# Attention 2 in 64x64 tiles, earlier bias rows, a third head buffer, and new orders in an eight-core Flamingo block

### What is the reference?

```python
x = x + tanh(g_xattn[0]) * L0_xattn(_layernorm(x), ctx_512, ctx_512)   # attention 1
x = x + tanh(g_ffn[0])   * L0_ffn(_layernorm(x), ...)                  # gated feed-forward, ternary weights
x = x + tanh(g_xattn[1]) * L1_xattn(_layernorm(x), ctx_512, ...)       # attention 2, 16 heads
x = x + tanh(g_ffn[1])   * L1_ffn(_layernorm(x), ...)                  # 8 experts, best 2 of them
...
# L1_xattn
q_hk = (hidden_q @ Wq.T).reshape(b, s, H, K)
q_big = einsum('bshk,hkq->bshq', q_hk, w_kc_q)
kv_rope = kv_c * cos[None] + _rotate_half(kv_c) * sin[None]
q_r = einsum('bshq,hqr->bhsr', q_big, W_qr)
k_r = einsum('bld,hdr->bhlr', kv_rope, W_kr)
attn = softmax(einsum('bhsr,bhlr->bhsl', q_r, k_r))
ctx_c = einsum('bhsl,bld->bhsd', attn, kv_rope)
ctx_lat = einsum('bhsd,hkd->bshk', ctx_c, w_kc_kv)
out = ctx_lat.reshape(b, s, H * K) @ Wo.T
```

### What does the change do?

- Attention 2's scores (`l_scores`) and contexts (`l_weighted`) are computed in 64x64 tiles: only the diagonal blocks of `kbd` and `vbd` are used, both batches in one call, with two banks each. The order of heads in the columns changes, and `sel1`, `selr`, `cnt` with it.
- The queries of attention 2 (`l_query`) go to banks 1, 3, 5 and 7 in turn instead of bank 1 alone.
- The maxima matrix of the feed-forward scales (`scale_sums`) goes to bank 3 rather than to the folding's bank 2.
- Bias rows come from DRAM in six equal copies at four row groups as soon as `brow` is zeroed, are scaled and split in place on GpSimd and VectorE, and each bias matmul uses 32 rows.
- `a_product` is computed in 32-column tiles.
- A third buffer for head weights lies in `w1T` and `w2T`.
- 26 filler matmuls (`keep_warm`) instead of 36, and new orders on every engine.

```diff
+        SCORE3, CONTEXT3 = [4, 6], [5, 7]
+        QUERY3 = [1, 3, 1, 5, 1, 7, 1, 1]
+        HOME, LOADS = (0, 1, 2, 0), (1, 1, 1, 2)
...
             def bias_in():
-                sp.wait_ge(q_bias, 10)
-                for row, part in enumerate((0, 1, 2, 0, 1, 0)):
-                    sp.dma_start(bgv[row:row + 1, :].rearrange("o (r n) -> o r n", r=16), bpart[:, part, :]).then_inc(ld_bias, 16)
+                sp.wait_ge(f_rz, 1)
+                for q in range(4):
+                    sp.dma_start(brow[32 * q:32 * q + 6, :], d["bias"][q]).then_inc(ld_bias, 16)
...
             def a_product(g, p):
                 for c in range(2):
                     for h in range(GROUP):
-                        last = pe.matmul(bank[2][:, (c * GROUP + h) * CD:(c * GROUP + h + 1) * CD], wq_in[:, p, h, c * P:(c + 1) * P],
-                                         vsb[:, h, :], start=True, stop=True)
+                        for q in range(4):
+                            last = pe.matmul(bank[2][32 * q:32 * q + 32, (c * GROUP + h) * CD:(c * GROUP + h + 1) * CD],
+                                             heads_in[g][3][:, h, c * P + 32 * q:c * P + 32 * q + 32], vsb[:, h, :], start=True, stop=True)
...
-            def f_prod(k, j):
+            def f_prod(j):
-                    for c in range(2):
-                        pe.matmul(dst, xqT[:, p, c, :], wgv[:, c, cols], start=(c == 0), stop=False)
-                    pe.matmul(dst, rqT[:, p], bgv[:, cols], start=False, stop=True).then_inc(made, 1)
+                    for k in range(2):
+                        rows = slice(64 * k + 32 * j, 64 * k + 32 * j + 32)
+                        pe.matmul(into[k][:, :], rqT[rows, p], bgv[rows, :], start=True, stop=False)
+                    for k in range(2):
+                        cols = slice(k * HID + j * 512, k * HID + (j + 1) * 512)
+                        for c in range(2):
+                            last = pe.matmul(into[k][:, :], xqT[:, p, c, :], wgv[:, c, cols], start=False, stop=(c == 1))
...
-            def l_scores(b):
-                    dst = bank[4][:, :].rearrange("p (k n) -> p k n", k=8)
-                    for n, (kp, qp) in enumerate(((0, 0), (0, 1), (1, 0))):
-                        pe.matmul(dst, kbd[:, t, kp, b], qa[:, p, qp, :, 64 * b:64 * b + 64], start=(n == 0), stop=False)
-                    for k in range(PAIRS1):
-                        last = pe.matmul(bank[4][:, 64 * k:64 * k + 64], sel1[:, k, :], nm3[:, p, 64 * b:64 * b + 64],
-                                         start=False, stop=(k == PAIRS1 - 1))
+            def l_scores(t, p):
+                for n, (kp, qp, b) in enumerate((kp, qp, b) for kp, qp in ((0, 0), (0, 1), (1, 0)) for b in range(2)):
+                    for r in range(2):
+                        rows = slice(64 * r, 64 * r + 64)
+                        for c in range(2):
+                            pe.matmul(of_batch(bank[SCORE3[r]][64 * c:64 * c + 64], b), kbd[rows, t, kp, b, rows],
+                                      qa[rows, p, qp, 4 * c:4 * c + 4, 64 * b:64 * b + 64], start=(n == 0), stop=False)
+                for r in range(2):
+                    for k in range(4):
+                        last = pe.matmul(bank[SCORE3[r]][:, k * P:(k + 1) * P], sel1[:, r, k, :], nm3[:, p], start=False, stop=(k == 3))
...
-            def l_weighted(b):
-                    for n, (vp, pp) in enumerate(((0, 0), (0, 1), (1, 0))):
-                        last = pe.matmul(bank[5][:, :], vbd[:, t, vp, b], PT3[:, p, pp, b], start=(n == 0), stop=(n == 2))
+            def l_weighted(t, p):
+                for n, (b, vp, pp) in enumerate((b, vp, pp) for b in range(2) for vp, pp in ((0, 0), (0, 1), (1, 0))):
+                    for c in range(2):
+                        rows = slice(64 * c, 64 * c + 64)
+                        for r in range(2):
+                            last = pe.matmul(of_batch(bank[CONTEXT3[c]][64 * r:64 * r + 64], b), vbd[rows, t, vp, b, rows],
+                                             of_batch(PT3[rows, p, pp, r], b), start=(n % 3 == 0), stop=(n % 3 == 2))
```

More of the change, by code:

```diff
@@ L569, in f_rparts @@
                 g.wait_ge(f_rq, 5 * t + 4)
[L570 removed]
+                g.tensor_copy(quarters[:, :, 5:6], rres[:, p, 1:2].unsqueeze(1).broadcast_to([P, 4, 1])).then_inc(f_rq, 1)
             def f_round(t, p):
@@ new lines, in _ @@
+                (bias_parts, (21, 26, 29)),
+                (router_weights, (36,)),
+                (rstd(g, ln2), (19, 28, 30, 39)),
+                (f_rparts, (25, 31, 38, 41)),
+                (b2_scale, (23,)),
+                (f_xbias, (34, 35, 47, 49)),
+                (zero_blocks, (13, 22)),
+                (f_round, (37, 40, 46, 52)),
+                (l_keys, (32, 27, 33)),
+                (rstd(g, ln3), (43, 51, 53, 54)),
+                (l_values, (48, 45, 50)),
+                (b2_parts, (24, 42, 44)),
@@ L738, in _ @@
+                (l_plow(0), (55, 57, 61, 66)),
+                (l_plow(1), (56, 58, 62, 67)),
+                (l_clow(0), (59, 64, 68, 73)),
+                (l_clow(1), (60, 65, 69, 74)),
+                (rstd(g, ln4), (63, 70, 72, 78)),
+                (e_comb, (71, 75, 80, 84)),
+                (e_low(0), (76, 81, 85, 88)),
+                (e_low(1), (77, 82, 86, 89)),
+                (e_low(2), (79, 83, 87, 90)))
         @block.scalar
@@ new lines, in _ @@
+                (a_exps(2), (13, 23, 30, 44)),
+                (a_exps(3), (14, 24, 34, 45)),
+                (a_oevac, (17, 31, 38, 48)),
+                (u_out, (18, 36, 53, 68)),
+                (v_out, (22, 39, 55, 71)),
+                (ternary_out, (26, 35, 42)),
+                (wa_high, (27, 43, 58, 75)),
+                (wb_high, (33, 49, 62, 80)),
+                (normalise(a, ln2, f_tr), (32, 47, 50, 63)),
+                (f_xevac, (46, 54, 60, 67)),
+                (f_silu(0), (51, 57, 64, 72)),
@@ new lines, in _ @@
+                (f_silu(1), (52, 59, 65, 74)),
+                (f_hevac, (61, 66, 76, 85)),
+                (l_keys_high, (56, 69)),
+                (normalise(a, ln3, l_tr), (70, 79, 83, 92)),
+                (l_tevac, (73, 81, 88, 96)),
+                (l_qevac(0), (77, 84, 93, 99)),
+                (l_qevac(1), (82, 87, 95, 105)),
+                (l_nmax, (89, 94, 102, 111)),
+                (l_values_high, (78, 86)),
+                (l_exps(0), (90, 98, 108, 116)),
+                (l_exps(1), (91, 101, 109, 117)),
@@ new lines, in _ @@
+                (a_pass1(0), (23, 32, 47, 65)),
+                (a_pass1(1), (26, 34, 49, 69)),
+                (a_pass1(2), (28, 35, 53, 72)),
+                (a_pass1(3), (31, 40, 57, 75)),
+                (a_maxT, (33, 46, 62, 79)),
+                (a_scores(0), (36, 50, 66, 83)),
+                (a_scores(1), (37, 51, 68, 84)),
+                (a_scores(2), (39, 55, 70, 87)),
+                (a_scores(3), (41, 56, 73, 89)),
+                (a_weighted(0), (42, 54, 76, 90)),
+                (a_weighted(1), (43, 61, 77, 91)),
@@ new lines, in _ @@
+                (a_weighted(2), (44, 63, 80, 92)),
+                (a_weighted(3), (45, 67, 81, 93)),
+                (scale_sums, (60,)),
+                (u_product, (48, 78, 98, 111)),
+                (v_product, (58, 82, 100, 115)),
+                (a_outT, (52, 74, 85, 95)),
+                (a_product, (64, 86, 102, 118)),
+                (b_product, (71, 94, 106, 122)),
+                (f_trans, (88, 99, 104, 112)),
+                (f_prod(0), (96, 101, 107, 114)),
+                (f_prod(1), (97, 103, 109, 116)),
@@ L1565, in scales @@
                 v.wait_ge(q_sum, 1)
-                v.tensor_scalar(gam[:, 0:3], bank[2][:, 0:3], 1.0 / (HID * D), 1e-5, ALU.mult, ALU.max).then_inc(q_gam, 1)
+                v.tensor_scalar(gam[:, 0:3], bank[3][:, 2 * P:2 * P + 3], 1.0 / (HID * D), 1e-5, ALU.mult, ALU.max).then_inc(q_gam, 1)
                 v.wait_ge(q_gam, 1)
-                v.reciprocal(rgam[:, 0:3], gam[:, 0:3]).then_inc(q_rg, 1)
+                v.reciprocal(rgam[:, 0:3], gam[:, 0:3]).then_inc(q_gam, 1)
+                for k in range(2):
+                    rows = slice(64 * k, 64 * k + 64)
+                    v.reciprocal(rcol[rows, :], gam[rows, k:k + 1]).then_inc(q_gam, 1)
             def ternary_round(k, p):
-                v.wait_ge(q_rg, 1)
+                v.wait_ge(q_gam, 2)
                 v.tensor_scalar(wraw[:, k], wraw[:, k], rgam[:, k:k + 1], BIG, ALU.mult, ALU.add).then_inc(q_r1, 1)
@@ new lines, in _ @@
+                (a_max(3), (20, 29, 36, 49)),
+                (a_qevac_late, (31, 41)),
+                (scales, (37,)),
+                (ternary_round, (38, 46, 54)),
+                (a_final, (35, 50, 57, 71)),
+                (sums2, (39, 59, 61, 72)),
+                (wa_low, (43, 63, 85, 109)),
+                (moments2, (40, 60, 65, 79)),
+                (variance2, (44, 62, 67, 83)),
+                (wb_low, (48, 70, 89, 115)),
```

(35 more changed lines are left out.)

590 lines of the change are left out of this document (245 added, 345 removed).

### Where does the old version spend its time?

How to read it: one execution, slowest core, us unless ns; L and a number is a source line. 1 busy time by engine, 2 the same in 40 slices (tenths; PEclk the granted TensorE clock), 3 DMA queues, 4 the chain that set the end, 5 groups by cost and what they waited for, 6 DMA issues and landing times.

```text
span 158.4 us, 4446 instructions; the slowest of 8 cores (154.5 to 158.4 us)
## 1 busy us (share of the span) xinstructions
PE 143.2 (90%) x1670; PEld 105.5 (67%) x1670; DVE 113.9 (72%) x274; ACT 113.4 (72%) x218; POOL 90.6 (57%) x167
## 2 busy tenths in 40 slices
PE   2973998998899979999999799999899999999993
PEld 0251545846645465878777557777479999999982
DVE  6595497979749939989886596946977787964341
ACT  3427699998999537867469898778649989546520
POOL 6606341683275784774464737686557386586660
PEclk9999699999999999999999999999999999999999
DMA  6799999992069993000274600000000000010000
GB/s 121 163 276 319 309 253 333 263 412 72 5 175 272 264 231 123 4 0 0 50 320 105 263 0 4 4 0 4 2 4 0 0 6 4 0 37 2 33 33 33
DMA packets 6948, 17.83 MB, mean 113 GB/s; under 512 B 2000, under 2 KB 3536, under 8 KB 6160
## 3 DMA queue, kind: packets, MB, share of 16 engines
q1 hardware_dynamic: 6928, 17.56, 37.9%
HBM read 17.00 MB, written 0.52 MB: 111 GB/s over the span
## 4 chain that ended last, share of the span: by engine, by line
PE 58%; DMA 12%; DVE 8%; ACT 7%; SPq 7%; issue 4%; POOL 2%; DVEq 0%; POOLq 0%
PE bank L1435 9%; PE bank L1480 8%; DMA arena<-in_w 6%; DMA arena<-in_Wo 6%; PE bank L1263 6%; PE bank L1376 5%; PE bank L1068 4%; PE bank L1311 3%; PE bank L1360 3%; SPq L453 3%; PE bank L1205 2%; PE bank L1232 2%; PE bank L1113 2%; PE bank L1457 1%; PE bank L1036 1%
## 5 line engine op out<-in xcount | busy, mean ns | idle before, releaser
L213 POOL TENSOR_TENSOR arena<-arena,half 128x1 f32<-128x1 f32 x16 | 10.7, 671 | 14.2 <-DVE arena L202 14.2
L1435 PE MATMUL bank<-arena,w1T 128*128 128x128 f16 x264 | 16.3, 219 | 0.0
L1480 PE MATMUL bank<-w2T,arena 128*128 128x256 f16 x132 | 15.7, 272 | 0.1
L688 POOL TENSOR_TENSOR arena<-arena 128x512 f16<-128x512 f32 (+1 forms) x12 | 12.6, 1058 | 5.3 <-ACT arena L973 5.3
L1036 PE MATMUL bank<-wA 128*128 128x512 f16 x36 | 12.7, 487 | 3.1 <-DVE wA L1546 3.1
L1435 PEld LDWEIGHTS bank<-arena,w1T 128*128 128x128 f16 x264 | 15.2, 98 | 0.1
L1632 DVE TENSOR_REDUCE arena<-bank 128x8 f32<-128x512 f32 x16 | 10.7, 687 | 5.9 <-PE bank L1113 5.9
L1480 PEld LDWEIGHTS bank<-w2T,arena 128*128 128x128 f16 x132 | 12.7, 98 | 1.8 <-POOL arena L688 0.4
L1263 PE MATMUL bank<-arena,wA 128*128 128x128 f16 x192 | 12.4, 219 | 0.7 <-DVE arena L1758 0.6
L696 POOL TENSOR_TENSOR arena<-arena 128x512 f16<-128x512 f32 x8 | 9.6, 1209 | 5.1 <-ACT arena L925 5.1
L961 ACT ACTIVATE arena<-bank,late 128x128 f32<-128x128 f32 x44 | 12.3, 386 | 0.3 <-PE bank L1435 0.3
(11 more groups left out here) (206 smaller groups left out, 385.5 us busy)
## 6 DMA issues: line engine op xcount, KB each, us to landing
arena<-in_w SPq DMA_DIRECT2D x3, 1024.0 KB, 13.0
arena<-in_Wq SPq DMA_DIRECT2D x4, 512.0 KB, 9.4
arena<-in_Wo SPq DMA_DIRECT2D x4, 512.0 KB, 11.4
arena<-in_Cq SPq DMA_DIRECT2D x4, 384.0 KB, 8.9
arena<-in_w1T SPq DMA_DIRECT2D x1, 1408.0 KB, 7.0
arena<-in_w2T SPq DMA_DIRECT2D x1, 1408.0 KB, 7.5
halves<-in_halves SPq DMA_DIRECT2D x1, 1280.0 KB, 15.3
arena<-in_Dq SPq DMA_DIRECT2D x4, 192.0 KB, 8.4
```

The costliest lines, as they stand in the source:

```text
L213: g.tensor_tensor(ln.rs[:, p, :], ln.ve[:, p, :], half[:, :], ALU.pow).then_inc(ln.rstd, 1)
L688: g.tensor_tensor(hs[:, p, 1, part], hf[:, p, part], hs[:, p, 0, part], ALU.subtract).then_inc(e_hs, 1)
L1435: last = pe.matmul(bank[HID4[(p + c) % 2]][:, (j - j0) * P:(j - j0 + 1) * P], w1T[:, wp, k, j * P:(j + 1) * P], xT4[:, p, xp, k, :], start ...
L1480: last = pe.matmul(bank[OUT4[t]][:, 0:D], hs[:, p, hp, j * P:(j + 1) * P], w2T[:, wp, j, :], start=False, stop=(j == EB - 1 and n == 2))
```

### How fast was the old version?

| what | value |
|---|---|
| timed executions | 158.65, 160.22, 160.49 us |
| median | 160.22 us |
| span of the profiled execution (slowest core, core 7) | 158.4 us |
| spans of the eight cores | 154.5 to 158.4 us |
| mean granted TensorE clock of the cores | 0.989 to 1.000 |
| TensorE matmul busy | 143.2 us (90%), 1670 instructions |
| VectorE, ScalarE busy | 113.9 us, 113.4 us (72% each) |
| GpSimd busy | 90.6 us (57%) |
| read from HBM | 17.00 MB |

### Did it help?

Slower: a run takes 4.0% more time than it did.

The change makes the kernel slower: 164.27 us (163.89 to 164.73, 4 runs) against 159.44 us (158.35 to 160.49, 4 runs) for the kernel before on the same chip, ratio 1.0401, 95% interval 1.0333 to 1.0469.

The account below looks back on a forecast made before the run. TensorE was taken to bound the kernel behind the first 20 us where the change acts. Of 13.7 us spared, 5, 1 and 1 us were counted, 7 us in all, giving 153.5 us, range 149.5 to 158.0.

Parts of the forecast that it names:

- TensorE's savings: Scores, contexts and selection 16.3 to 7.6 us, bias matmuls 3 us less, folding 2 us less: 13.7 us of TensorE work.
- The doubt named: Tiles differing in rows don't overlap: 192 matmuls cost 22.7 us instead of 13.1, ending near 165 us; slower overall had 0.08.
- the sum: Whole kernel: 5 us in attention 2, 1 in the first feed-forward part, 1 from folding, loads and bias; 7 us in all.
- 5 us of gain for attention 2: Attention 2: of 8.7 us spared in scores, contexts and selection, 5 us counted as shorter kernel time.
- GpSimd's wider bias work takes some back: Bias rows: wider work on GpSimd returns part of the 7 us gain; no size given.
- TensorE bounds this kernel where the change acts: From 90 to 120 us TensorE is busy 29.1 of 30 us; sparing it can shorten that stretch some 6 us.
- The first feed-forward part and folding: 1 us from the first feed-forward part, 1 us from folding, earlier head loads and a bias no longer holding the queue.

### Why was the prediction wrong?

The prediction was 153.5 us, 149.5 to 158.0, with 0.74 on faster; the kernel took 164.27 us, slower by 4.0% (3.3% to 4.7%). Below, full-clock cores are those with a mean granted clock of 0.999 or more; their median span went from 155.0 to 155.2 us before to 160.0 us after.

**The main cause.** It is what attention 2 took on with its tiles: scores and contexts of both batches in one call instead of two, banks then shared by steps that had their own (contexts with output products, reciprocals' products with token transposes), and an order made to fit. Attention 2 and the orders behind the feed-forward part alone changed, in an otherwise old kernel, gave 163.2 us, 3.3% slower (2.2% to 4.4%), and 158.2 us on the full-clock cores: 3.1 of the 4.9 us. The last tile then took 46.2 us for attention 2 instead of 42.8, and TensorE, busy 40.6 us there as before, idled 5.6 us instead of 2.2.

The tiles themselves are not what costs. With full-width matmuls in their place, whose products are not the right ones, and all else as changed, the kernel took 169.42 us, and 164.3 on the full-clock cores: the rest of the change costs 9.1 us, and the tiles give 4.3 of them back. In the otherwise old kernel, under its old orders, with the output products in other banks and full-width matmuls, it was 164.91 us, 3.7% slower (3.3% to 4.1%), and tiles put back into this gave 3.0 us; but 2.9 of the 5.0 us that TensorE idled more in that run were waits for the banks chosen for it.

**TensorE's savings: right in size.** The prediction had scores and contexts fall from 13.1 to 5.6 us, and they fell to 6.8; selection from 3.2 to 2.0, and it fell to 2.5; the bias matmuls from 6.1 to 3.1, and they did. The folding matmul was put at 2 us less of 7.8 and fell to 4.7 (3.6 and 1.1 us in its two groups). Together that is 13.1 us less, where 13.7 were forecast. TensorE's busy time as a whole fell by only 6.5 us on the full-clock cores (142.0 to 135.5), since the times of groups overlap and don't add up to it. The doubt named, that tiles of different rows wouldn't run side by side and the kernel would end near 165 us, is refuted, and that the time came near that number is chance: a quarter tile costs 35 ns where a full one costs 118.

**The step that failed: the sum put no price on what the tiles displace.** It set 5 us of gain for attention 2 against nothing but "GpSimd's wider bias work takes some back". Merged calls, shared banks and the orders that they ask for lengthen a tile's way, and their price is more than the gain. An estimate from the two runs above: 3.1 us of loss with tiles in attention 2 alone, and 4.3 us that the tiles are worth in the change, make some 7.4 us. "New orders" were part of the change and not costed either. With the old ones put back the change took 177.03 us and lost 11.5% (10.9% to 12.1%), not 4.0%: a ring of output products, their read-out of 0.5 us, and the next tile's contexts ran through one bank. With the output products kept out of the contexts' way it took 166.93 us, 6.3% slower (4.6% to 7.9%), 8 to 10 us less, part of it clock. The change's new orders hide most of this ring: they put contexts and outputs far enough apart, and 0.7 us of its wait is left.

**"TensorE bounds this kernel where the change acts": true in part.** A busy share of 29.1 in 30 us was read as a bound, and 5 of the 8.7 us to be spared in attention 2 were counted. The old kernel with 7.0 us of those matmuls left out, and nothing else changed, ran only 2.1 us faster (ratio 0.9885, 0.9821 to 0.995), 2.7 at full clock: of 5.4 us less work in that part, 3.0 became idle time. There what TensorE was spared paid for less than half. In the changed kernel the tiles' 5.2 us less of matmul time gave 4.3 us, and TensorE's idle time over the span didn't change (24.4 against 24.3 us). There it paid for most. The share that was counted, 5 of 8.7 us, lies between the two, so this step isn't what turned the sign.

**The first feed-forward part and folding: 2 us counted, none seen.** In the first 80 us TensorE was busy 64.0 us instead of 71.8 (full-clock cores), and the tiles came no earlier for it: the last tile left the feed-forward part 5.6 us later (84.8 against 79.2 us). From 40 to 50 us VectorE was busy 9.1 of 10 us (9.8 on the slowest core), before 6.8: it now splits bias parts on all 128 partitions, 0.88 and 0.74 us each, and some of its other operations take several times longer beside GpSimd's wide ones. How much of that delay reaches the end is smaller: the whole change against attention 2 alone changed is 1.8 us at full clock (160.0 against 158.2), and the new early code in the old orders cost 1.4 (158.7 against 157.25, one core against four). Which of bias rows, third buffer, fewer fillers and early orders carries it was not separated, and the early parts were not run without the new attention 2.

**The clock adds a little.** After the change TensorE had less to do early, with 26 fillers and not 36: on the slowest core it was busy 7.0 and 7.3 of 10 us from 30 to 50, where a full-clock core before was busy 9.1 and 9.2. Seven of eight cores show a granted clock of 0.83 to 0.95 in one or two of the 10 us stretches between 20 and 60 us, where one of eight did before. That the one leads to the other was not tested, and the full-clock core after was busy only 8.0 and 6.9 us there. The gap between full-clock cores (4.8 to 5.0 us) and that of the median times (4.8 us) are alike, since the slowest core before mostly had such a dip too; so the clock is no main cause.

What stays open: how the price divides between merged calls, each shared bank and the new orders. The trace of the kernel with attention 2 alone changed puts 2.0 us of wait on the maxima ahead of the first merged scores, 1.4 us on VectorE's split of the reciprocals and 0.7 us on the bank of contexts and outputs, but none was undone alone.

### What carries over to other kernels?

A TensorE that is busy 97% of a stretch is not shown to bound it: leave some of its work out of the old kernel first, and see what the time does. Here 7.0 us of matmuls were worth 2.1. The answer holds for the structure in which it is measured: in the new one 5.2 us were worth 4.3.

Before tiling a product for TensorE's sake, list the banks and the calls that the tiles need, and who loses a bank or now gets two results at once instead of one after another. A bank shared by two links of one tile-to-tile chain can cost more (8 to 10 us here, under the old order) than all that the tiles spare.

When a change comes with new orders, test the change under the old orders and with its banks freed: that tells what the orders repair. Then look whether the freed bank has put a wait somewhere else, as it did here (1.7 to 2.1 us for the last contexts).

### What did the runs show of the hardware?

Row tiles in different banks ran nearly fully side by side: 96 matmuls of 64x64 with 256 columns took 3.4 us, 35 ns each, against 118 ns for a full-array one, although each one's own mean time was the same 273 ns. In fp32 with 64 columns, `a_product` went from 64 matmuls in 7.8 us (122 ns each) to 256 of 32 columns' width in 4.7 us (18 ns each, so 73 ns for the four that do one full matmul's work).

Some VectorE operations between SBUF tiles took several times longer while GpSimd ran a wide one. `a_final` (128x256 floats), 485 ns on every tile before, took 1960 ns in the change from 26.2 us on, with a GpSimd product running from 26.0 to 27.9; before, it started just behind that product. Two full-clock cores of the full-width form of the change show the same. Two routing operations on 128x64 floats, 0.24 and 0.21 us before with GpSimd idle, took 0.92 and 1.12 us beside a GpSimd subtraction, and ended with it. The split of the reciprocals took 1.04 us instead of 0.23 in the same way, and TensorE waited 1.4 us for it. The eight groups of operations between SBUF tiles that grew most add 11 us on a full-clock core, where VectorE's whole busy time grew by 10.3; not each of them was matched with a GpSimd operation. A read-out of a bank beside the same GpSimd subtraction took its usual 0.69 us in the kernel before. No run isolates this.

The granted clock could fall where TensorE was far from idle: to 0.67 in a stretch where it was busy 9.2 of 10 us, behind one in which it was busy 7.8. The low clock itself lengthens the busy time, as the 24 output matmuls show that took 4.23 us there and 2.74 us at 0.99.
